# Feed-forward tail of a transformer block: two hidden buffers in place of four, and another order of the last normalization and of the tail

## What was changed

The GELU results go to two SBUF tiles instead of four, and the hidden products to two PSUM banks instead of three; `h(n)` now waits for GELU n-2 and GELU n waits for `f(n-2)`. Chunk 3 accumulates in a PSUM bank of its own. The words of the last step and of the tail are put in another order on TensorE, ScalarE and VectorE: `root0` (with `spread0` after it) and `oe0` against the first GELU among them. The arithmetic is the same.

```diff
         w1_sb, w2_sb = swapped[0], swapped[1]
-        hidden_bank = [KB[0], KB[1], SP[:, 1, :]]
-        hidden_sb = [rope[:, i * LNC:(i + 1) * LNC] for i in range(4)]
-        ff_out = [MP[:, 0, :], MP[:, 1, :], SP[:, 0, :], MP[:, 0, :]]
+        hidden_sb = turned[0:2]
+        ff_out = [MP[:, 0, :], MP[:, 1, :], SP[:, 0, :], SP[:, 1, :]]
...
# ScalarE
-                do["n"] = last_step(([norm(LN3)], ["square0 square1", "square2", "root0"]))
+                do["n"] = last_step(([norm(LN3)], ["square0", "square1", "square2"]))
...
                     act.wait_ge(s_h, n + 1)
-                    if n == 0:
-                        act.wait_ge(x.kl, NK * STEPS)
-                    wait(act, s_f, n - 3)
-                    act.activation(hidden_sb[n % 4], hidden_bank[n % 3][:, :], ACT.Gelu, bias=cols[:, 12 + f:13 + f]
+                    wait(act, s_f, n - 1)
+                    act.activation(hidden_sb[n % 2][:, :], KB[n % 2][:, :], ACT.Gelu, bias=cols[:, 12 + f:13 + f]
                                    ).then_inc(s_g, 1)
 
-                run_words("e3 out0 e4 out1 e5 out2 e6 g0 g1 oe0 g2 g3 g4 g5 g6 g7 bsquare0 g8 broot0 g9 g10 g11 bout0 "
-                          "g12 g13 g14 g15", of(do, STEPS - 1), norm(LN3), norm(LNL, "b"), {"g": gelu})
+                run_words("e3 root0 e4 out0 e5 out1 e6 out2 oe0 g0 g1 g2 g3 g4 g5 bsquare0 g6 broot0 g7 g8 bout0 "
+                          "g9 g10 g11 g12 g13 g14 g15", of(do, STEPS - 1), norm(LN3), norm(LNL, "b"), {"g": gelu})
...
# VectorE
-                do["n"] = last_step(([norm(LN3)], ["centre0", "centre1 centre2", ""]))
+                do["n"] = last_step(([norm(LN3)], ["centre0", "centre1", "centre2"]))
...
-                run_words("inverse unit0 unit1 unit2 rc0 dv0 ad0 y0 bcentre0 binverse0 y1 bunit0 y2 y3",
+                run_words("inverse unit0 unit1 unit2 rc0 dv0 ad0 bcentre0 y0 binverse0 bunit0 y1 y2 y3",
                           of(do, STEPS - 1), norm(LN3), norm(LNL, "b"), {"y": add_ff})
...
# TensorE
-                                     ["mean0", "mean1", "mean2 var0", "var1", "var2", ""]))
+                                     ["mean0", "mean1", "var0", "mean2", "var1", "var2"]))
...
-                    if n == 2:
-                        pe.wait_ge(x.e, NU * STEPS)
-                    wait(pe, s_g, n - 2)
-                    pe.matmul(hidden_bank[n % 3][:, :], w1_sb[:, f * D:(f + 1) * D], ainT[:, c * LNC:(c + 1) * LNC],
+                    wait(pe, s_g, n - 1)
+                    pe.matmul(KB[n % 2][:, :], w1_sb[:, f * D:(f + 1) * D], ainT[:, c * LNC:(c + 1) * LNC],
                               start=True, stop=True).then_inc(s_h, 1)
...
                     pe.wait_ge(s_g, n + 1)
-                    if c == 3 and f == 0:
-                        pe.wait_ge(s_y, 1)
-                    pe.matmul(ff_out[c], w2_sb[:, f * D:(f + 1) * D], hidden_sb[n % 4],
+                    if c == 2 and f == 0:
+                        pe.wait_ge(x.e, NU * STEPS)
+                    pe.matmul(ff_out[c], w2_sb[:, f * D:(f + 1) * D], hidden_sb[n % 2][:, :],
                               start=(f == 0), stop=(f == FF - 1)).then_inc(s_f, 1)
...
-                run_words("v3 p1 s3 p2 spread0 s4 p3 spread1 s5 p4 spread2 s6 p5 h0 h1 p6 h2 f0 h3 sum0 f1 h4 f2 h5 f3 "
-                          "o0 h6 f4 h7 bmean0 f5 h8 f6 bvar0 h9 f7 h10 f8 bspread0 h11 f9 f10 h12 f11 h13 h14 f12 "
-                          "h15 f13 f14 f15", of(do, STEPS - 1), {"spread": chunks_mean["spread"]},
+                run_words("v3 p1 s3 spread0 p2 s4 spread1 s5 p3 spread2 s6 p4 p5 h0 h1 p6 f0 h2 f1 h3 sum0 f2 h4 f3 "
+                          "h5 o0 f4 h6 f5 bmean0 h7 f6 bvar0 h8 f7 h9 bspread0 f8 h10 f9 h11 f10 f11 h12 h13 f12 "
+                          "h14 f13 h15 f14 f15", of(do, STEPS - 1), {"spread": chunks_mean["spread"]},
```

## The program it belongs to

```python
attn_in = _adaln(x, cond, ln1_w, ln1_b, g1_w, g1_b, b1_w, b1_b)
x = _attn(attn_in, attn_in, sa_wq, sa_wkv, sa_wo, sa_bo) + x
cross_in = _adaln(x, cond, ln1_w, ln1_b, g1_w, g1_b, b1_w, b1_b)
ctx_n = _ln(context, ca_lnc_w, ca_lnc_b)
x = _attn(cross_in, ctx_n, ca_wq, ca_wkv, ca_wo, ca_bo) + x
ffn_in = _adaln(x, cond, ln2_w, ln2_b, g2_w, g2_b, b2_w, b2_b)
h = jax.nn.gelu(ffn_in @ ff_w1 + ff_b1, approximate=False)
x = h @ ff_w2 + ff_b2 + x
```

## Baseline

| | |
|---|---|
| time, median of 3 | 1986.92 us (1985.08 to 1987.87) |
| time of the profiled execution | 1985.08 us |
| its span | 1983.3 us |
| TensorE (PE) busy | 1915.2 us, 97% of the span |
| VectorE (DVE) busy | 1570.7 us, 79% |
| GpSimd (POOL) busy | 1265.8 us, 64% |
| ScalarE (ACT) busy | 984.3 us, 50% |
| mean granted TensorE clock | 0.991 |
| chain of waits that ended last | PE 77%, POOL 6%, DMA 6%, DVE 5%, issue 3% |

### One profiled run, no edit

The page is one execution under the profiler, slowest core; times in us unless marked ns, Lnnn a source line. Parts: engine busy times, 40 slices in busy tenths (PEclk is TensorE's granted clock), DMA queues, the critical chain, the costliest instruction groups (busy, mean ns, idle before and its releaser), DMA issues.

```text
span 1983.3 us, 53782 instructions
## 1 busy us (share of the span) xinstructions
PE 1915.2 (97%) x20840; PEld 1327.3 (67%) x20840; DVE 1570.7 (79%) x2291; ACT 984.3 (50%) x1587; POOL 1265.8 (64%) x819
## 2 busy tenths in 40 slices
PE   6989998988999999999999999999999999999998
PEld 3666776754667767666676766666676677676663
DVE  4888888887888888888888888888888888888852
ACT  3555555544544545544455454445445445555455
POOL 6667655423676766667677667666766766766662
PEclk8999999998999999999999999999999999999999
DMA  5222223211111111111111111111111111111110
GB/s 192 76 83 77 76 82 102 76 50 48 50 50 56 51 56 58 49 49 50 56 51 59 55 50 50 55 52 55 57 51 50 50 55 52 56 58 49 46 35 22
DMA packets 110871, 118.90 MB, mean 60 GB/s; under 512 B 26528, under 2 KB 74784, under 8 KB 110624
## 3 DMA queue, kind: packets, MB, share of 16 engines
q1 hardware_dynamic: 110624, 115.46, 17.8%
HBM read 36.71 MB, written 1.05 MB: 19 GB/s over the span
## 4 chain that ended last, share of the span: by engine, by line
PE 77%; POOL 6%; DMA 6%; DVE 5%; issue 3%; SPq 1%; ACT 1%; DVEq 0%; POOLq 0%; ACTq 0%
PE S L1356 19%; PE OB L1370 17%; PE PB L1295 9%; PE PB L1308 8%; PE S L1327 7%; POOL psum_acc L682 4%; DMA swapped<-turned 4%; DMA qswapped<-qturned 2%; PE PB L1379 2%; PE PB L1280 2%; PE OB L1231 1%; PE PB L1249 1%; PE S L1203 1%; PE PB L1389 1%; DVE nmx L942 1%
## 5 line engine op out<-in xcount | busy, mean ns | idle before, releaser
L682 POOL TENSOR_TENSOR psum_acc<-psum_acc,P 124x1024 f32<-124x1024 f32 (+1 forms) x320 | 690.2, 2157 | 113.7 <-ACT P L825 96.5
L825 ACT ACTIVATE P<-S 124x1024 f32<-124x1024 f32 (+1 forms) x448 | 431.7, 964 | 462.8 <-PE S L1356 461.0
L1039 DVE TENSOR_REDUCE mxc<-S 128x2 f32<-128x1024 f32 x384 | 468.7, 1221 | 85.6 <-PE S L1327 85.0
L1370 PE MATMUL OB<-P,V 124*64 124x256 f32 (+1 forms) x3328 | 428.5, 381 | 0.0
L675 POOL TENSOR_TENSOR psum_acc<-P 124x1024 f32<-124x1024 f32 x64 | 152.4, 2381 | 318.8 <-ACT P L825 318.8
L1370 PEld LDWEIGHTS OB<-P,V 124*64 124x64 f32 (+1 forms) x3328 | 223.5, 136 | 132.5 <-issue 38.6
L1356 PE MATMUL S<-QH,KH 64*124 64x256 f32 (+1 forms) x1664 | 254.5, 302 | 1.7 <-ACT P L825 1.7
L703 ACT ACTIVATE V<-PB 124x512 f32<-124x512 f32 (+1 forms) x320 | 156.7, 490 | 172.1 <-PE PB L1169 83.2
L1004 DVE TENSOR_TENSOR turned<-PB,rope 128x512 f32<-128x512 f32 (+1 forms) x256 | 146.0, 570 | 118.7 <-PE PB L1295 118.5
L1356 PE MATMUL S<-QH,KL 64*124 64x256 f32 (+1 forms) x1664 | 234.4, 277 | 0.0
L1356 PE MATMUL S<-MX,share 64*124 64x256 f32 (+1 forms) x1664 | 234.4, 277 | 0.0
(11 more groups left out here) (169 smaller groups left out, 2999.3 us busy)
## 6 DMA issues: line engine op xcount, KB each, us to landing
swapped<-turned SPq DMA_DIRECT2D x512, 128.0 KB, 2.1
kv_w<-sa_kv_dram SPq DMA_DIRECT2D x64, 128.0 KB, 2.3
qswapped<-qturned SPq DMA_DIRECT2D x128, 64.0 KB, 1.9
kv_w<-ca_kv_dram SPq DMA_DIRECT2D x64, 96.0 KB, 2.2
ctxT_all<-ctx_dram SPq DMA_DIRECT2D x8, 624.0 KB, 5.1
q_w<-sa_wq_dram SPq DMA_DIRECT2D x64, 64.0 KB, 2.0
q_w<-ca_wq_dram SPq DMA_DIRECT2D x64, 64.0 KB, 2.0
o_w<-ca_wo_dram SPq DMA_DIRECT2D x64, 64.0 KB, 2.0
```

The costliest lines, as they stand in the source:

```text
L682: pool.tensor_tensor(acc, acc, P_of(J, c)[0:rows, :, 0:w], ALU.add).then_inc(x.acc, 1)
L825: act.activation(P_of(J, c)[0:rows, :, 0:w], SP[0:rows, :, 0:w], ACT.Exp, scale=SCALE).then_inc(x.e, 1)
L1039: dve.tensor_reduce(mxc[:, t, :, c:c + 1], MP[:, :, 0:w], AX.X, ALU.max).then_inc(x.am, 1)
L1370: ins = pe.matmul(OB[half(h), 0:N], Vb[J % 2][0:w, t, half(h)], P_of(J, c)[0:w, h, k * N:(k + 1) * N], start=(t == 0), stop=(t == len(a_.t ...
```

## Measured

Slower: a run takes 0.88% more time than it did.

The changed kernel takes 2003.84 us (median of 5 runs, 1999.13 to 2007.86) against 1985.97 us (5 runs) on the same chip: a ratio of 1.0088, 95% interval 1.0076 to 1.0099. It is slower by 0.9%, about 17.5 us by the ratio and 17.9 us by the two medians. The profiled execution took 1998.8 us, the shortest of the 13 on record for this kernel.

A forecast was written before the change was run, and what follows sets the result against it. TensorE, busy 10.00 of 10 us in the feed-forward tail, was taken to set the end, every new wait paid in full. 6.4 + 2.5 + 4.0 made about +13 us, plus a likely 2 us of clock: 2001.8 us, range 1997.0 to 2005.5.

The forecast's parts named there:

- The root chain: Before spread0, after s3: TensorE waits about 6.5 us for exponential, load, root and reciprocal; old 1.74 us wait goes; nets +6.4 us.
- Copy of the attention output ahead of the first GELU: Tail after p6: 0.4 of copy, 1.3 of table load and 0.7 of GELU with no product ready, +2.5 us.
- Chunk 3's norm between the GELUs: Feed-forward tail: words between GELUs no longer hide; f6 waits 1.3, f7 1.8, f9 0.9 us, together 4.0 us.
- The clock: After the 6.5 us wait: a drop of TensorE's granted clock would cost about 2 us more, counted as likely.
- The buffers: Feed-forward tail: with a lead of one product, a 0.69 us GELU still hides behind 1.72 us of products.
- The way to no slowdown: Tail: TensorE's queued products cover most waits and the root stage gains 1.74 us: about 1986 us; held unlikely, same 0.03.

## Looking back

### Why the prediction was right, and which terms were off

The prediction was 2001.8 us, slower, with a range of 1997.0 to 2005.5; the kernel took 2003.84 us against 1985.97 us. The main cause is that in the last step and the feed-forward tail, where TensorE sets the end, the new order of the words leaves TensorE nothing to do while the third layer norm's root chain runs: it waits 6.49 us. With that norm's order alone put back the kernel took 1994.42 us (ratio to the kernel before 1.0039, where the changed kernel has 1.0088). The whole tail, from the last row maxima to TensorE's end, grew from 61.46 to 77.93 us in the profiled executions. Part of that is TensorE at a slower clock; with this part taken off, the tail is called "at full clock" below. It divides as follows.

- **The root chain: 6.4 us net forecast, 6.27 us measured** (tail at full clock 74.59 us, with the norm's order back 68.32 us). The wait itself was forecast from its parts, exponential, table load, root and reciprocal, as 6.5 us. It is 6.49 us: 1.02, 1.28, 0.68 and 3.35 us end to end, plus hand-overs of 0.01 to 0.06 us. The step from there to the net cost does not hold. The forecast said that the 1.74 us wait before the scores of unit 3 goes and that a moved variance product gives about 0.4 us back; 6.5 - 1.74 + 0.4 is 5.2 us, not 6.4. The rest is a wait that it did not name: the first variance product now stands where it waits 1.09 us for the first square. The moved third one waits 0.28 us, and a later scores product 0.15 us: 6.49 + 1.09 + 0.28 + 0.15 - 1.74 = 6.27 us. That those scores start nearly when they did came out (0.36 us earlier, counted from the mark), but for a reason that is mostly another, so the good net figure is in part luck.
- **Copy of the attention output ahead of the first GELU: 2.5 us forecast, 2.48 us of wait.** With the third norm's order put back and that copy behind the first two GELUs as well, 0.21 us of wait stays and the tail at full clock falls from 68.32 to 66.03 us, by 2.29 us.
- **Chunk 3's norm between the GELUs: 4.0 us forecast as three waits of 1.3, 1.8 and 0.9 us.** The waits are 1.16, 1.51 and 0.56 us, so each was put too high, while the stretch cost more than their sum: 66.03 - 61.46 = 4.57 us. This is by subtraction, as no run put the order of this stretch back alone. What the forecast left out is that the matmul pair behind a wait takes 1.13 us in the changed kernel's chain of waits (start us, us, engine, output, line), against 0.86 us for a pair of the same size in a full stream:

```profile
1972.65 1.13 PE S L1446 x2
...
1976.90 1.13 PE S L1446 x2
1978.03 0.86 PE PB L1438 x2
...
1982.42 1.13 PE S L1446 x2
```

  With the 0.21 us before the first second-layer product these are four waits: 3.44 us of idle and 4 x 0.27 = 1.1 us for starting again, 4.5 of the 4.57 us. That the 0.27 us is the restart itself is read from these rows and was not tested apart.
- **The clock: 2 us forecast, in one place; 3.34 us measured, in two.** This is the term that was furthest off. The forecast counted one fall as likely and did not work out its 2 us from a row. The fall came as forecast and cost 1.64 us: TensorE's mean granted clock was 0.58 in the 4 us in which the 6.5 us wait ended. What the forecast did not count is a second fall, behind the 2.5 us wait (mean clock 0.62 over 4 us), which cost 1.70 us. With eight otherwise useless products put into the two waits, the long wait ended when it had before, at 24.25 us from the mark against 24.26 us, but the clock stayed at 1.00, and the tail fell by 3.37 us (1999.91 us in all). It is not a fixed price: in a second profile of the changed kernel it was 2.79 us, all behind the long wait, and with the old buffers 2.57 + 1.69 us. What decides in which execution the clock falls, and for how long, stays open. The Trainium skill says ("TensorE: Matmul & The Clock Gate", Part 1) that the gate follows how busy TensorE has been of late and that its window is free-running, not reset by the kernel. The traces agree with that as far as they go: the same wait of 6.5 us cost 1.64, 2.57 and 2.79 us in three executions.
- **The sum.** 6.4 + 2.5 + 4.0 made about 13 us; at full clock the tail grew by 74.59 - 61.46 = 13.13 us, as 6.27 + 2.29 + 4.57. The first two terms were too high and the third too low, so the sum is closer than its parts. The clock adds 3.34 us: 16.47 us. The ratio of all runs makes it 17.5 us. The 1 us between the two is not assigned: the code ahead of the tail is the same in both kernels, and its length scattered by 6 us over the profiles.
- **The buffers: no term forecast, none found.** The forecast held that with a lead of one product a GELU of 0.69 us still hides, so that only the order costs. With four GELU tiles and three hidden banks back and the new order kept, every wait was the same and the tail at full clock 74.58 us; the time was 2000.51 us, and a second run of the changed kernel gave 2001.84 us. Under the old order the smaller buffers do cost 1.8 us of tail (1988.92 us, ratio 1.0015), since that order uses the depth.
- **The way to no slowdown, that queued products would cover the waits,** did not come about: the waits stand in full on TensorE's own timeline.

One more reading bears on the table loads. The Trainium skill ("ScalarE: Activation LUTs", What ACT_TABLE_LOAD costs) gives about 1283 ns for the load and 1380 ns of drain with it, 2.66 us for a switch. The load agrees, 1.28 us; the drain does not show: the exponential ends at 1934.44 us, the load runs from 1934.47 and the root from 1935.76 us, so the switch cost 1.3 us here, and the measurement decides. With the page's 2.66 us the wait at the root would have been about 7.8 us, an estimate, and not 6.49.

### What to carry to other kernels

When engines run fixed programs and one is full, price a reordering by the longest chain through the others between two of its words: add up their durations from the timeline, subtract the full engine's own work that stays between, and what is left is paid whole. Buffers only matter where the order runs far enough ahead to use them. Behind every wait of the tensor engine of a couple of us add a term for the clock, with a spread, and compare profiles by a stretch between two marks that all have, since the start of the tail scattered by 6 us here.

### What the runs showed of the hardware that I had not expected

The clock can fall behind a wait of only 1.74 us: in the kernel before it kept 1.00 behind that wait; in the changed kernel with the third norm's order and the copy of the attention output put back, with the same wait in the same place, it went to 0.57 in the next 4 us and cost 1.65 us. Of four profiles with this wait it held in three and fell in one. Where no products were put in, it fell behind the 2.48 us wait in three profiles of four and behind the 6.5 us wait in all three. These are few executions, and no run varied the length of a wait by itself.

And useless matmuls in a wait can save time: 16 more matmul instructions (eight products) made the changed kernel's tail 3.37 us shorter.
